# Fused attention and feature layer: work order planned with engine clocks, score bursts of two heads or three places, feature sum moved from TensorE to VectorE

## Chip, cores, metric

One Trainium2 chip, 8 cores. Each core runs the same program on its own 4 of the 32 sequences; no data passes between cores. The metric is the device time of the slowest core in microseconds. The profile is of core 5, the slowest of the profiled execution.

## The reference

For each sequence of 2048 tokens and 1024 channels, in f32, with weights from outside:

```python
x = x + attention(layernorm(x))      # 16 heads of 64, causal, scores / 8, out projection with bias
x = x + features(layernorm(x))
# features: s = x @ Win + bin                      (1024 -> 64)
#           h = relu(s[..., None] * W1 + b1)       (64 -> 64 x 16)
#           g = sum over the 16 of h * W2, + b2    (64)
#           out = g @ Wout + bout                  (64 -> 1024)
```

## The kernel before

**Tiling.** A block i is 512 tokens (4 tiles of 128) of one sequence; 16 blocks, four to a sequence. Keys and values of a sequence stay in SBUF (`s_k`, `s_v`), so a block's heads attend to 4, 8, 12 or 16 key tiles: the first block of a sequence has the least attention work, the fourth the most. The last block of all is split into two halves of 256 queries for its attention (`blocks`, line 44).

**Kinds of work on TensorE** (`tensor`, line 670). Chains of 8 matmuls of 512 columns that fill one PSUM bank: QK (line 736), V, OP (out projection), SC (`x @ Win`), FC (line 762: the sum over 16 with W2 as a matrix `s_fmat`); WO is a single matmul per bank (line 768). A chain's bank must be emptied by VectorE or ScalarE before its next use. S (line 693) is a round of scores for one head: two slots, each 1024 columns of f32 (two banks), made by matmuls of 64 rows that run in pairs on the two halves of the array. A (line 713) multiplies the exponentials of a round with V: 16 matmuls of 65 columns (10 in a head's last round), accumulated in `psO`.

**The other engines.** ScalarE takes the exponential of each slot (line 907), the eight RELUs RE of the features (line 921), the two steps LR of a layer norm's root (914, 916), and in second and third blocks the evictions of QK and V (`on_act`, line 525). VectorE does the remaining evictions, the layer norm statistics LS (844) and normalization LN (858), the division of a head's products (829, 833), the additions of OP and WO to the rows (871), the SC and FC evictions (878, 885). GpSimd multiplies the masks of diagonal tiles (981), adds the out bias to rows (XB, 990) and issues the late weight loads in block 0 (`late_weights`, 940). SyncE issues the DMAs in the order of the steps: rows in (LX, LXR), transposes (T1, T2, CT), q and k rearranged (655 to 661), results out (666).

**PSUM.** `psS` has 6 banks: slots 0 and 1 take four, the last two are either a third slot or the chain banks psF[1] and psF[2] (line 482). psF[0] is a bank of its own, `psO` the last. In fourth blocks (`SLOTS`, 272) the two-slot rounds rotate over three slots and chains use bank 0 only (lines 491 to 517).

**Order.** One list of steps is made by `plan` (288) and each engine walks through it, skipping what isn't its own; it works strictly in that order and waits on semaphores. Block i's rounds are interleaved with chains by `tokens` (142), a list written by hand: V and QK that block i still needs, OP, SC, FC and WO of block i-1, and V and QK of block i+1; layer norms, DMAs and RELUs are hung on the end of chosen chains. Two chain matmuls at a time (`PART`) are taken until TensorE's estimated work (`round_us`) has reached its even share of ScalarE's exponentials. The planner has no clock for VectorE, and none for banks. The last block and the end have their own list (`last_tokens`, 83) and lags (80).

Of the kernel before, what the change touches and what calls it, by code (L numbers as in the profile page):

```python
# [16 lines left out]
NH = 16  # L17
# [9 lines left out]

# [3 lines left out]

Round = namedtuple("Round", "blk i t0 nt h first last slots")
Slot = namedtuple("Slot", "pieces c0 c1 mask")

HALF = (0, 1, 1, 0)

# [6 lines left out]
def slots_of(i, t0, nt):  # L49

    past = 4 * (i % NG) + t0
    out = []
    if nt == 4:
        for k in range(0, past, 2):
            a = HALF[k % 4]
            out.append(Slot(((a, k, 512 * a, 0, 512), (1 - a, k + 1, 512 - 512 * a, 0, 512)), 0, 1024, None))
        out.append(Slot(((0, past, 0, 0, 512), (1, past + 1, 512, 128, 384)), 0, 896, (0, 512, 0)))
        out.append(Slot(((1, past + 2, 256, 256, 256), (0, past + 3, 512, 384, 128)), 256, 640, (256, 256, 0)))
        return out
    q = t0 * 128  # L60
    for k in range(0, past - past % 4, 4):
        out.append(Slot(tuple((HALF[n], k + n, 512 * HALF[n] + 256 * (n // 2), q, 256) for n in range(4)),
                        0, 1024, None))
    if past % 4:
        out.append(Slot(((0, past - 2, 512, q, 256), (1, past - 1, 0, q, 256),
                         (1, past, 256, q, 256), (0, past + 1, 768, q + 128, 128)), 0, 896, (0, 512, 256)))
    else:
        out.append(Slot(((0, past, 256, q, 256), (1, past + 1, 512, q + 128, 128)), 256, 640, (256, 256, 0)))
    return out

def rounds_of(blk, nst):
    i, t0, nt = blocks(nst)[blk]
    slots = slots_of(i, t0, nt)
    return [Round(blk, i, t0, nt, h, n == 0, n + 2 == len(slots), slots[n:n + 2])
            for h in range(NH) for n in range(0, len(slots), 2)]

LATE = 7
LAGS = (("SC", "OP", 7.5), ("FC", "SC", 12.0), ("WO", "FC", 1.0))  # L80

def last_tokens(part, nst):

    st, epi = nst - 1, nst - 2
    C, H = [], []

    def chain(kind, i, a=0, b=0, side=()):
        C.append((kind, i, a, b, 0, list(side)))  # L90

    def ln(i, t):
        return [("LN", i, 1, t), ("T2", i, t, 0)]

    if part == 0:
        for t in range(4):
            chain("V", st, t, 1, [("LXR", epi, t, 0)] + [("XB", epi, t, h) for h in range(2)])
        for u in range(LATE, 8):
            for k in range(2):
                chain("QK", st, u, k)  # L100
# [967 lines left out]
```

## Time and profile before

| | |
|---|---|
| median of 3 runs | 1820.84 us (1820.27 to 1822.57) |
| profiled execution, its own time | 1822.96 us |
| its span on core 5 | 1821.4 us |
| spans of all 8 cores | 1805.6 to 1821.4 us |
| mean granted TensorE clock per core | 0.976 to 0.980 of full |
| instructions | 40868, of them 16002 matmuls |

The span runs from the first to the last instruction of a core. "Busy" is the time in which an engine executes at least one instruction; matmuls overlap, so a step from one start to the next says more than a length. Idle time in brackets stands before the first instruction of a row, with what released it.

### The profile page before, as it was taken

What the parts mean: (1) busy time and instruction counts of PE and PEld (TensorE: products, weight loads), DVE (VectorE), ACT (ScalarE), POOL (GpSimd) and SP (SyncE); (2) the same over time, 40 slices, a digit from 0 to 9 for tenths busy, and PEclk for the clock granted to TensorE, in tenths of its full rate; (3) what the DMA queues carried; (4) which work ended last, traced back from release to release, by engine and by line L of the source; (5) the groups of instructions that cost most, each with busy time, mean ns of one, the idle gap of its engine ahead of it and who ended that gap; (6) DMA issues with size and microseconds to landing.
All of it is one profiled execution on the core that took longest, in us unless ns stands there. A gap on an engine that the chain in (4) does not pass through costs nothing.

```text
span 1821.4 us, 40868 instructions; the slowest of 8 cores (1805.6 to 1821.4 us)
## 1 busy us (share of the span) xinstructions
PE 1668.6 (92%) x16002; PEld 836.8 (46%) x16002; DVE 797.8 (44%) x1673; ACT 1290.5 (71%) x1738; POOL 494.3 (27%) x665
## 2 busy tenths in 40 slices
PE   3779999999899999999999999999999999999875
PEld 1334445445444445445444445445444444545442
DVE  2423545444374534355255534454345443532433
ACT  0235688888936788878946688878964778788892
POOL 0222424122142423113133423213114232413211
PEclk8889999999999999999999999999999999999986
DMA  7675645253164636244244826343237554423113
GB/s 146 108 147 122 125 125 110 53 142 82 56 165 105 166 83 150 56 123 103 44 130 120 195 59 160 85 125 86 49 102 149 139 121 128 91 62 114 29 49 106
DMA packets 332558, 196.22 MB, mean 108 GB/s; under 512 B 289295, under 2 KB 305679, under 8 KB 332368
## 3 DMA queue, kind: packets, MB, share of 16 engines
q1 hardware_dynamic: 326912, 184.64, 41.2%
q0 software_dynamic: 4656, 8.92, 3.3%
q8 instruction: 128, 2.10, 0.5%
q14 instruction: 62, 0.51, 0.1%
q10 hardware_dynamic: 800, 0.05, 0.0%
HBM read 85.00 MB, written 33.55 MB: 65 GB/s over the span
## 4 chain that ended last, share of the span: by engine, by line
PE 66%; ACT 10%; DVE 7%; DMA 5%; issue 5%; SPq 4%; POOL 1%; DVEq 0%; ACTq 0%; POOLq 0%
PE psS L676 23%; PE psF L676 19%; PE psS L707 12%; PE psO L730 11%; ACT s_probs L907 7%; ACT s_ct L921 3%; DVE s_st L844 2%; SPq L655 2%; DVE s_xln L858 2%; DMA s_xr<-x 1%; DMA s_xl<-x 1%; DVE s_xr L871 1%; DMA s_wv<-wv_r 1%; DMA s_xlnT<-s_xln 1%; POOL s_probs L981 1%
## 5 line engine op out<-in xcount | busy, mean ns | idle before, releaser
L907 ACT ACTIVATE s_probs<-psS 128x1024 bf16<-128x1024 f32 (+2 forms) x1280 | 1065.9, 899 | 397.3 <-PE psS L707 393.1
L981 POOL TENSOR_TENSOR s_probs<-s_probs,s_tril 128x256 bf16<-128x256 bf16 x512 | 337.5, 678 | 1227.3 <-ACT s_probs L907 1227.0
L730 PEld LDWEIGHTS psO<-s_v,s_probs 128*128 128x128 bf16 x8704 | 351.7, 98 | 183.9 <-issue 39.9
L730 PE MATMUL psO<-s_v,s_probs 128*128 128x65 bf16 x8704 | 375.2, 194 | 26.2 <-DVE s_combn L833 19.0
L707 PE MATMUL psS<-s_q,s_k 64*128 64x512 bf16 (+2 forms) x1392 | 358.3, 338 | 20.3 <-ACT s_probs L907 13.3
L707 PE MATMUL psS<-s_qx,s_k 64*128 64x512 bf16 (+2 forms) x1392 | 358.1, 338 | 16.4 <-ACT s_probs L907 15.8
L676 PE MATMUL psS<-s_xlnT,s_wqk 128*128 128x512 bf16 x1152 | 288.2, 382 | 3.5 <-DMA s_wqk<-wqk_p 3.1
L676 PE MATMUL psF<-s_xlnT,s_wqk 128*128 128x512 bf16 x896 | 229.7, 385 | 28.3 <-DMA s_xlnT<-s_xln 25.7
L829 DVE RECIPROCAL s_rc<-psO 128x4 f32<-128x4 f32 (+1 forms) x272 | 47.0, 173 | 336.8 <-PE psO L730 336.0
L676 PEld LDWEIGHTS psS<-s_xlnT,s_wqk 128*128 128x128 bf16 x1152 | 102.5, 98 | 151.4 <-issue 45.6
L990 POOL TENSOR_TENSOR s_xr<-s_xr,s_ob 128x512 f32<-128x512 f32 x124 | 142.5, 1168 | 31.2 <-DMA s_xr<-x 31.2
L676 PEld LDWEIGHTS psF<-s_xlnT,s_wqk 128*128 128x128 bf16 x896 | 77.9, 99 | 149.8 <-issue 61.8
L676 PE MATMUL psS<-s_wv,s_xlnT 128*128 128x512 bf16 x536 | 135.2, 389 | 10.4 <-DMA s_wv<-wv_r 10.4
L676 PE MATMUL psF<-s_wv,s_xlnT 128*128 128x512 bf16 x488 | 128.3, 390 | 11.6 <-DMA s_xlnT<-s_xln 10.5
L871 DVE TENSOR_TENSOR s_xr<-psF,s_xr 128x512 f32<-128x512 f32 x135 | 92.2, 683 | 94.6 <-PE psF L676 71.0
L676 PE MATMUL psF<-s_ow,s_ct 128*128 128x512 bf16 x496 | 129.9, 386 | 1.2 <-DMA s_ct<-s_combn 1.0
L676 PE MATMUL psS<-s_ow,s_ct 128*128 128x512 bf16 x528 | 128.9, 382 | 1.2 <-DVE s_xr L871 1.2
L921 ACT ACTIVATE s_ct<-s_xln,s_b,s_w 128x512 bf16<-128x512 f32 (+1 forms) x136 | 99.6, 795 | 25.5 <-DVE s_xln L878 25.5
L833 DVE TENSOR_TENSOR s_combn<-psO,s_rc 128x256 bf16<-128x256 f32 (+1 forms) x272 | 111.2, 409 | 9.4
L707 PEld LDWEIGHTS psS<-s_q,s_k 64*128 64x128 bf16 x1392 | 89.9, 94 | 52.1 <-ACT s_probs L907 23.5
L707 PEld LDWEIGHTS psS<-s_qx,s_k 64*128 64x128 bf16 x1392 | 89.9, 94 | 46.3 <-ACT s_probs L907 25.6
L871 DVE TENSOR_TENSOR s_xr<-psS,s_xr 128x512 f32<-128x512 f32 x113 | 77.0, 685 | 76.6 <-PE psS L676 44.7
(71 smaller groups left out, 1021.4 us busy)
## 6 DMA issues: line engine op xcount, KB each, us to landing
s_xl<-x SPq DMA_DIRECT2D x64, 512.0 KB, 5.1
s_xr<-x SPq DMA_DIRECT2D x64, 512.0 KB, 5.8
out<-s_xr SPq DMA_DIRECT2D x62, 512.0 KB, 3.6
s_qx<-s_q SPq DMA_DIRECT2D x256, 64.0 KB, 2.0
s_k<-s_kst SPq DMA_DIRECT2D x512, 32.0 KB, 1.9
s_wqk<-wqk_p POOLq DMA_DIRECT2D x8, 512.0 KB, 7.7
s_ct<-s_combn SPq DMA_TRANSPOSE x136, 2.7
s_wv<-wv_r POOLq DMA_DIRECT2D x4, 512.0 KB, 8.3
```

Of the source, the lines that this page charges most:

```text
L655: e.dma_start(dst[64 * par:64 * par + 64, :, hd, :], src[64 * hd:64 * hd + 64, (slice(0, 4, 3), slice(1, 3))[par], :]).then_inc(k_in[u], 16)
L676: mm = e.matmul(psF[f][0:rows, 0:mv.shape[-1]], lhs(c), mv, start=c == 0, stop=c == 7, skip_group_check=True)
L707: mm = e.matmul(psS[:, o:o + nq], s_k[lo:lo + 64, ko:ko + 128], q[lo:lo + 64, u * QB + q0:u * QB + q0 + nq], start=True, stop=True, skip_g ...
L730: mm = e.matmul(psO[:, k * 65:(k + 1) * 65], P[:, o:o + 128], s_v[:, (kt * NH + r.h) * 65:(kt * NH + r.h + 1) * 65], start=opening, stop=r ...
L829: w.on(e.reciprocal(rc, ov[:, :, 64:65]), attended, a + 1).then_inc(recipd, 1)
L833: w.on(e.tensor_tensor(dst, ov[:, :, 0:64], rc.broadcast_to([128, nt, 64]), ALU.mult), recipd, head + 1).then_inc(normed, 1)
L844: e.bn_stats(s_st[a][:, b * 12 + h * 6:b * 12 + h * 6 + 6], src[:, h * 512:(h + 1) * 512]).then_inc(stat[a], 1)
L871: w.on(e.tensor_tensor(xr, psF[bank[key]], xr, ALU.add), *filled(key)).then_inc(free[bank[key]], 1)
L907: w.on(e.activation(s_probs[(a % 2) * 2 + j][:, c0:c1], psS[:, o + c0:o + c1], AF.Exp, bias=0.0, scale=0.125), scored, 2 * a + j + 1).then ...
L921: e.activation(s_ct[i % 2][:, a * QB + tk.start:a * QB + tk.stop], s_s[i][:, tk], AF.Relu, bias=s_b1[:, a:a + 1], scale=s_w1[:, a:a + 1]). ...
L981: w.on(e.tensor_tensor(dg, dg, tri, ALU.mult), expd, 2 * a + j + 1).then_inc(masked, 1)
L990: e.tensor_tensor(x, x, s_ob[:, c], ALU.add).then_inc(biased, 1)
```

## The change

Four things are changed together.

- *The plan.* `plan`, `tokens` and `last_tokens` are replaced by a class `Plan`. It keeps a time for TensorE (`now`) and a clock for VectorE, ScalarE, GpSimd and SyncE, charges each operation a duration, and knows when a bank or a place of scores is empty. Chains stand in one list of work (`stage`); the first within 40 whose inputs and bank are ready is taken, one matmul at a time (`PART = 1`). Side work waits in queues by kind and is put into the list when its inputs are there and its engine has come to it. It also picks the bank of each chain, and for each QK and V eviction the engine that would be done first. The exponential E, k and q copies IN and stores ST become steps of their own.
- *Bursts.* A round becomes a burst of one to three slots at fixed places 0, 1, 2 (place 2 is the two chain banks). In first blocks a burst holds two heads: near-diagonal slot of head h, the far-diagonal slots of both heads side by side (768 columns), near-diagonal slot of head h+1. In the fourth blocks of the first three sequences a head has bursts of 3, 3 and 2 slots in place of four of 2. Second and third blocks and the two half blocks keep two slots or their former slots. `attended` counts each slot, so an exponential waits for its own buffer alone.
- *Feature sum.* In blocks 0 to 13 FC is gone from TensorE. VectorE does eight FA (multiply RELU j by its column of W2 and add to `s_acc`, 128x512 f32), SyncE copies the upper 64 partitions to the lower ones (FD), and one FG adds both halves and b2 into `s_g`, for which WO now waits. `s_acc` and `s_s` are the second layer norm's two buffers, so the next block's LN and SC wait for FG. Blocks 14 and 15 keep FC.
- *Late weights* are issued by GpSimd at a burst's scores, two heads' at once, instead of after the masks of a round.

The core of the diff:

```diff
+THREE = (0, 3)
+VECTOR = (0, 1, 2, 3)
+PB = 4
...
+def far_diagonals(h, past):
+
+    return (((h, 1, past + 2, 0, 256, 256), (h, 0, past + 3, 512, 384, 128),
+             (h + 1, 1, past + 2, 256, 256, 256), (h + 1, 0, past + 3, 640, 384, 128)),
+            0, 768, ((0, 256), (512, 128)))
...
+    if past == 0 and 0 in THREE:
+        for h in range(0, NH, 2):
+            out.append([near_diagonal(h, 0), far_diagonals(h, 0), near_diagonal(h + 1, 0)])
+        return out
...
+        else:
+            out += [pairs[0:3], pairs[3:6], diag]
...
+PART = 1
+MM = 0.2183
+LOOK = 40
+GUARD = 0.3
...
+def on_vector(i, nst):
+
+    return i < nst - 2 and i % NG in VECTOR
...
+    QUEUES = ("E", "IN", "CT", "FG", "LR1", "LR0", "LN1", "T2", "FA", "RE", "FD", "LN0", "T1", "LS1", "LS0", "XB", "ST", "LXR",
+              "LX")
+    AHEAD = {"E": 0.9, "CT": 0.1, "RE": 0.6, "LR0": 0.6, "LR1": 0.6}
...
+    def pick_bank(self, length):
+
+        ready, busy = [], []
+        for f in range(3):
+            at = max(self.bank_at[f], self.slot_at[2] if f else 0.0)
+            if f and self.third_soon and self.limit - self.spent < length + GUARD:
+                continue
+            (ready if at <= self.now + 0.02 else busy).append((at, f))
+        if ready:
+            return (max if self.third_soon else min)(ready, key=lambda x: x[1])
+        return min(busy)
...
+    def evict(self, key, fin, both, busy):
+        if both and max(self.clk["ACT"], fin) + 0.65 < max(self.clk["DVE"], fin) + busy + 0.12 + WAIT[self.group]:
+            self.on_act.add(key)
+            return self.run("ACT", 0.5, 0.15, fin)
+        return self.run("DVE", busy, 0.12, fin)
...
+            self.side("RE", "ACT", ("RE", i, j, g), (("SC", i, g, 0),), 0.51 / passes, 0.3)
+        outs = tuple(("PE", ("WO", i - 1, 3, r)) for r in range(2)) if i else ()
+        if on_vector(i, self.nst):
+            for j in range(8):
+                self.side("FA", "DVE", ("FA", i, j, 0), (("RE", i, j, 0),), 0.67, 0.1)
+            self.side("FD", "SP", ("FD", i, 0, 0), (("FA", i, 7, 0),), 0.6, 2.0)
+            self.side("FG", "DVE", ("FG", i, 0, 0), (("FD", i, 0, 0),) + outs, 0.67, 0.1)
...
+            for k in burst_of[n]:
+                product(k)
+            while self.spent < self.limit - PART * MM / 2:
+                if not self.fill():
+                    break
...
+                elif s.kind == "FD":
+                    w.wait_ge(summed, 8 * vectored(i + 1))
+                    w.wait_ge(relud, 8 * (i + 1))
+                    e.dma_start(s_s[i][0:64, :], s_acc[64:128, :]).then_inc(odd_in, 16)
...
+                elif s.kind == "FA":
...
+                        w.on(e.scalar_tensor_tensor(s_acc, relu, w2, s_acc, ALU.mult, ALU.add),
+                             summed, 8 * vectored(i) + a).then_inc(summed, 1)
+                elif s.kind == "FG":
...
+                    w.on(e.scalar_tensor_tensor(s_g[0:64, :], s_acc[0:64, :], s_b2[:, 0:1], s_s[i][0:64, :],
+                                                ALU.add, ALU.add), odd_in, 16 * vectored(i + 1)).then_inc(g_done, 1)
...
+                if s.kind == "E":
+                    c0, c1 = bursts[a].slots[b].c0, bursts[a].slots[b].c1
+                    o = bursts[a].slots[b].place * 1024
+                    k = seq(bursts, a, b)
+                    if k >= PB:
+                        w.wait_ge(attended, consumed[k - PB])
+                    w.on(e.activation(s_probs[k % PB][:, c0:c1], psS[:, o + c0:o + c1], AF.Exp,
+                                      bias=0.0, scale=0.125), scored, k + 1).then_inc(expd, 1)
```

## Rows read from the trace of the kernel before

**Rows 1.** The page, part 1: busy us (share of the span) x instructions.
```profile
PE 1668.6 (92%) x16002; PEld 836.8 (46%) x16002; DVE 797.8 (44%) x1673; ACT 1290.5 (71%) x1738; POOL 494.3 (27%) x665
```

**Rows 2.** By block: start:end, us, busy PE, PEld, DVE, ACT, POOL, clock, DMA, GB/s.
```profile
47.50:152.60 105.10, 80.20 (x501) 36.13 (x500) 34.12 (x73) 32.79 (x55) 30.13 (x48) 0.90 0.71 129
...
504.30:580.90 76.60, 75.16 (x514) 35.58 (x516) 43.72 (x93) 37.95 (x65) 31.41 (x42) 1.00 0.55 130
580.90:677.60 96.70, 94.08 (x833) 46.10 (x832) 45.35 (x97) 72.99 (x105) 30.41 (x40) 1.00 0.50 128
677.60:791.50 113.90, 111.50 (x1152) 56.96 (x1149) 52.58 (x108) 92.84 (x119) 29.17 (x40) 1.00 0.46 111
791.50:927.80 136.30, 128.16 (x1448) 66.14 (x1446) 55.72 (x110) 117.72 (x144) 29.14 (x40) 0.99 0.35 87
...
1640.30:1782.00 141.70, 118.40 (x1607) 70.12 (x1603) 50.88 (x129) 117.95 (x144) 35.39 (x45) 0.94 0.24 71
```

**Rows 3.** Chain of waits in order of time, first block: start, us, what.
```profile
550.00 3.02 PE psS L676 x14
```

**Rows 4.** Timeline of TensorE, block 7: start, us, what, operands, count.
```profile
857.82 0.66 PE L730 MATMUL psO<-s_v,s_probs 128*128 128x65 bf16 x16
858.41 0.39 PE L707 MATMUL psS<-s_q,s_k 64*128 64x512 bf16 x1
...
858.64 0.38 PE L707 MATMUL psS<-s_q,s_k 64*128 64x512 bf16 x1
...
858.95 0.60 PE L676 MATMUL psF<-s_xlnT,s_wqk 128*128 128x512 bf16 x2
```

**Rows 5.** Group of the products, whole span: busy us, mean ns; idle before, releaser.
```profile
L730 PE MATMUL psO<-s_v,s_probs 128*128 128x65 bf16 x8704 | 375.2, 194 | 26.2 <-DVE s_combn L833 19.0 <-POOL s_probs L981 6.7
```

**Rows 6.** Timeline of all engines, end of block 7.
```profile
909.59 1.27 DVE L844 BATCH_NORM_STATS2 s_st<-s_xl 128x6 f32<-128x512 f32 x2
...
912.42 0.64 DVE L871 TENSOR_TENSOR s_xr<-psF,s_xr 128x512 f32<-128x512 f32 x1
...
913.21 0.38 PE L770 MATMUL psF<-s_wout,s_g 65*128 65x512 bf16 x1 [2.01 <-DVE s_xr L871]
...
915.31 1.94 ACT L907 ACTIVATE s_probs<-psS 128x1024 bf16<-128x1024 f32 x2 [1.80 <-PE psS L707]
915.63 2.70 PE L676 MATMUL psF<-s_xlnT,s_wqk 128*128 128x512 bf16 x8
```

**Rows 7.** Stretches of 2 us there, columns as in rows 2.
```profile
912.00:914.00 2.00, 0.62 (x8) 0.37 (x9) 1.92 (x6) 1.50 (x2) 0.00 (x0) 0.97 0.00 0
914.00:916.00 2.00, 2.00 (x19) 0.82 (x17) 0.31 (x1) 0.69 (x1) 0.00 (x0) 0.50 0.31 74
```

**Rows 8.** Groups by line and shape, whole span: busy us, mean ns; idle before, releaser.
```profile
L907 ACT ACTIVATE s_probs<-psS 128x896 bf16<-128x896 f32 x256 | 235.7, 921 | 221.0 <-PE psS L707 219.4
L907 ACT ACTIVATE s_probs<-psS 128x384 bf16<-128x384 f32 x256 | 125.9, 492 | 0.0
L921 ACT ACTIVATE s_ct<-s_xln,s_b,s_w 128x512 bf16<-128x512 f32 x120 | 91.6, 823 | 14.6 <-DVE s_xln L878 14.6
...
L871 DVE TENSOR_TENSOR s_xr<-psF,s_xr 128x512 f32<-128x512 f32 x135 | 92.2, 683 | 94.6 <-PE psF L676 71.0 <-PE psF L770 20.4 <-POOL s_xl L990 2.4
...
L981 POOL TENSOR_TENSOR s_probs<-s_probs,s_tril 128x256 bf16<-128x256 bf16 x512 | 337.5, 678 | 1227.3 <-ACT s_probs L907 1227.0
```

**Rows 9.** Timeline of VectorE and GpSimd, last half block.
```profile
1765.17 0.98 DVE L858 TENSOR_SCALAR s_xln<-s_xl,s_mv,s_rs 128x512 bf16<-128x512 f32 x2
...
1767.07 1.34 DVE L858 TENSOR_SCALAR s_xln<-s_xl,s_mv,s_rs 128x512 bf16<-128x512 f32 x2
...
1767.20 0.93 POOL L981 TENSOR_TENSOR s_probs<-s_probs,s_tril 128x256 bf16<-128x256 bf16 x1 [5.50 <-ACT s_probs L907]
```

**Rows 10.** DMA issues: queue, count, KB each, median us to landing.
```profile
s_qx<-s_q SPq DMA_DIRECT2D x256, 64.0 KB, 2.0
```

**Rows 11.** Timeline of TensorE, block 0: the longest stop.
```profile
113.89 1.44 PE L676 MATMUL psF<-s_wv,s_xlnT 128*128 128x512 bf16 x3 [10.46 <-DMA s_xlnT<-s_xln]
```

More of the change, by code:

```diff
@@ L51, in slots_of, with burst_slots @@
+def burst_slots(i, t0, nt):
     past = 4 * (i % NG) + t0
     out = []
[L53 to L58, printed above, removed]
-        return out
@@ L435, in build_program @@
     nst = nseq * NG
-    steps = plan(nst)
-    rounds = [r for b in range(nst + 1) for r in rounds_of(b, nst)]
+    bursts, tasks = attention(nst)
+    steps, bank, on_act = Plan(nst, bursts, tasks).made()
     with ExitStack() as st:
@@ L519, in build_program @@
-        mask_no = {}
-        for a, r in enumerate(rounds):
-            for j in range(2):
-                if r.slots[j].mask:
-                    mask_no[a, j] = len(mask_no) + 1
-        def on_act(s):
-            return s.kind in ("QK", "V") and s.i % NG in (1, 2) and s.i > 0
+        nth, used = {}, [0, 0, 0]
+        after_chain, after_slot = {}, {}
+        last_third = 0
+        for s in steps:
+            key = s[:4]
+            if s.kind == "S":
+                for j, sl in enumerate(bursts[s.a].slots):
+                    after_chain[s.a, j] = tuple(used[1:]) if sl.place == 2 else (0, 0)
+                    if sl.place == 2:
+                        last_third = seq(bursts, s.a, j) + 1
+            elif s.kind in PSF_KINDS and s.c0 == 0:
+                f = bank[key]
+                nth[key] = used[f]
+                after_slot[key] = last_third if f else 0
+                used[f] += 1
@@ new lines, in build_program @@
+        place_exp, last_exp, mask_no = {}, [0, 0, 0], {}
+        for n, bu in enumerate(bursts):
+            for j, sl in enumerate(bu.slots):
+                place_exp[n, j] = last_exp[sl.place]
+                last_exp[sl.place] = seq(bursts, n, j) + 1
+                if sl.masks:
+                    mask_no[n, j] = len(mask_no) + 1
+        consumed, task_end, parts = {}, {}, 0
+        for k, (n, at) in enumerate(tasks):
+            for j, _ in at.parts:
+                parts += 1
+                consumed[seq(bursts, n, j)] = parts
+            task_end[k] = parts
@@ L821, in vector @@
                 if s.kind == "A":
[L822 to L823 removed]
+                    n, at = tasks[a]
+                    if not at.last:
                         continue
[L825 removed]
+                    nt, head = bursts[n].nt, bursts[n].blk * NH + at.h
                     unit, hd = divmod(head, 2)
```

887 lines of the change are left out of this document (503 added, 384 removed).

## Prediction, made before the change was run

> **What bounds the kernel now.** I read the page's busy shares first, then busy time by block, then the order of matmuls inside a block, and last the places where TensorE stands still. TensorE is busy 92% of the span, ScalarE 71%, VectorE 44%, GpSimd 27% [rows 1]. Cut by blocks of 512 tokens (four per sequence; a cut lies where a block's first scores begin), the shares say more [rows 2]. In a sequence's first block (504.3 to 580.9) TensorE is busy 75.2 of 76.6 us, in the second (580.9 to 677.6) 94.1 of 96.7, in the third 111.5 of 113.9: there it is the bound, and whatever leaves its queue leaves the time. In the fourth (791.5 to 927.8) it is busy 128.2 of 136.3 and ScalarE 117.7: 8.1 us are lost between the two. The first 150 us and the last two half blocks follow other limits: in 47.5 to 152.6 TensorE is busy only 80.2 of 105.1, and in 1640.3 to 1782 ScalarE with 118.0 of 141.7 as much as TensorE with 118.4.
>
> **The change part by part.**
>
> *Feature chain.* In 14 of 16 blocks the FC chain (8 matmuls of 512 columns) goes. 14 chain matmuls took 3.02 us [rows 3], 0.216 each, so a chain is 1.73 us and 14 chains are 24.2. All 14 run in blocks 1 to 14, where TensorE is the bound or nearly: **-24.2**. The bounds are 0 (all of it turns into waiting) and 24.2.
>
> *Fewer bursts.* In the first blocks a burst now holds two heads (8 for 16), in the three full fourth blocks three places (48 for 64): 4 x 8 + 3 x 16 = 80 bursts fewer with the same matmuls. What does a burst cost beside its matmuls? The 16 products begin at 857.82 and the scores at 858.41; by their length of 0.66 [rows 4], less the 0.19 of the last one [rows 5], they step by 0.031, so 0.09 of the 0.59 is the turn to scores. Inside the burst the second pair follows after 0.23, but the next chain only 0.31 after that: 0.08 for the turn back [rows 4]. So 0.17 to 0.18 per burst: 80 x 0.18 = **-14.4**, with bounds of 0 and 15.
>
> *Order planned with engine clocks.* Why are 8 us lost in a fourth block? At its end VectorE does layer-norm statistics from 909.59 on ahead of the addition that empties a bank for WO (912.42); the WO matmul waits 2.01 us for it, the scores behind it in TensorE's queue come late, ScalarE idles 1.80 us for them, and a chain of 8 that then starts takes 2.70 us [rows 6] where 7 x 0.216 + 0.38 = 1.9 is usual; the granted clock in 914 to 916 was 0.50, the 1.2 GHz level, after TensorE had been busy 0.62 of 2 us [rows 7]. A planner that charges VectorE for the statistics and asks whether a bank is free should put another chain there. Three full fourth blocks at 8.1 us lose 24.3. Bounds: 0 and 24.3. I take 60%, **-15**, since some of it is ScalarE being nearly full: with 128.2 - 1.7 - 16 x 0.18 = 123.6 us for TensorE, ScalarE's 117.7 leave 5%, and every burst of three must find three places emptied.
>
> *Feature sum on VectorE.* 112 new FA instructions have no row. The nearest are the addition with two inputs, 128x512 f32, at 0.68 [rows 8], and the SBUF-to-SBUF normalization, 0.49 when two stand together [rows 9]; I take 0.68, the one with two inputs. That is 5.5 us in a block, 76 in all; FG replaces the FC's own eviction. VectorE goes from 44% to 48% of the span, and in a first block from 43.7 to 49 of some 74 us. The cover is that idle time; without it each FA ahead of an eviction holds a bank up to 0.7 us. The WO matmuls now wait for the last RE, one FA, a DMA of 2.0 us (as the small q copies land [rows 10]) and FG, together some 4 us against 2.5 before for the FC chain and its eviction; chains of the next block stand ready to be put between, and the rest of the block's readers (the next layer norm's second buffers, the CT transposes two blocks on) come tens of us later. SP's queue takes 14 more issues of about 0.6 us; behind them stand k and q copies, wanted a head or more later. The additional constant load is one small DMA at the start.
>
> *Third place in the first blocks.* A burst there now takes both chain banks of psS until its last exponential is done. Exponentials of 896, 768 and 896 columns take about 2.4 us (0.92 twice, the middle one between 0.49 and 0.92, less the 0.1 by which neighbours overlap) [rows 8]; products of 0.6 us and one chain of 1.73 us in the remaining bank cover that, if that bank is free. ScalarE does 32 exponentials fewer there, and has 38 us idle in the block, so that brings nothing. For this and for FA ahead of evictions I take **+6**: 1.8 us (2.4 less the products) in 3 of the 32 bursts; bounds 0 and the slower rival below.
>
> *Start and end.* In block 0 TensorE stands still for DMAs, longest for s_xlnT, 10.5 us up to 113.89 [rows 11]. The late weights are now issued two at a burst and ahead of the masks of that burst, and other rows are loaded earlier; but the transposes still wait for block 0's last QK chain and stand behind the same copies on SP's queue. In the last two half blocks ScalarE is as full as TensorE, and FC stays there. I take 0 for both, bounds -12 and +12. Evictions of QK and V are now chosen by clocks between ScalarE and VectorE; that brings nothing while neither is the bound.
>
> **Sum**: -24.2 - 14.4 - 15 + 6 = -47.6 us on the profiled execution (span 1821.4, 1822.96 with what lies around it), so 1775.4; the median of the runs, 1820.84, lies 2.1 lower: **1773**.
>
> **Port between VectorE and GpSimd.** Two normalizations took 0.98 us at 1765.17 and 1.34 at 1767.07, where a mask on GpSimd ran beside them and took 0.93 [rows 9] in place of a mean of 0.68 [rows 8]. So the two engines hold each other up, by 0.36 and 0.25 us. The sum above charges nothing for that to FA. The Trainium skill, "SBUF — State Buffer" (Who interferes with whom), says that a VectorE instruction with two SBUF inputs and a GpSimd instruction that reads SBUF exclude each other for a whole instruction; FA is of that kind, where the additions from PSUM were not. By that rule the sum would be that of the third rival.
>
> **The rivals.**
> 1. *The fourth blocks don't gain* (chance 0.17). Bursts of three in lockstep with ScalarE: the next burst can't finish until the third exponential has ended, so any matmul too many leaves ScalarE idle. For it: ScalarE busy 117.7, and 0.12 us lost on each of 48 bursts would use up the 5.9 us of slack. Against it: before, the loss sat in a few places, not in every burst. The 3 FC chains (5.2) and 48 turns (8.6) in them are then lost as well, with the 15: 1773 + 29 = 1802.
> 2. *Start or end improve too* (0.14). The copies and loads go out by readiness; -12 there, and most of the remaining 9 us in the fourth blocks: 1752.
> 3. *VectorE and GpSimd block each other* (0.10). GpSimd is busy 0.21 of a fourth block and 0.41 of a first [rows 2]; 112 x 0.3 x 0.36 = 12 us on VectorE, in the worst case all passed on through banks and masks: 1785.
> 4. *Slower: chains starve for banks in the first blocks* (0.07). If psF holds an unemptied chain whenever a burst has taken the third place, TensorE waits 2.4 - 0.6 = 1.8 us in each of 32 bursts, and the next chain runs at 1.2 GHz as the one above did (2.70 against 1.9, 0.8 more [rows 6]): 32 x 2.6 = 83, so 1773 - 6 + 83 = 1850. It decides from 1.7 us lost per burst on ((47.6 + 6) / 32). Against it: the planner may pick any bank, and a first block has 9 us between bursts.
> 5. *The change does not do what it says* (0.04): the plan's own figures are off (it charges RE 0.51 us where the row has a mean of 0.82 [rows 8]), later work queues behind it, and what is saved turns into waiting everywhere: about 1820, no change.
> The forecast itself has 0.48, with 1762 to 1788 as its own range.
>
> **How the numbers follow.** Less than 0.2%, 3.6 us, is about what a measurement of this kernel cannot tell from no change. Faster: 0.48 + 0.17 + 0.14 + 0.10 = 0.89; same: 0.03 of rival 5; slower: rival 4 and the rest of 5, 0.08. The range reaches from rival 2 to a little beyond rival 1, 1748 to 1806; outside are rivals 4 and 5 and the edges of the others.
>
> **What would show it.** PE matmuls 112 fewer (16002 to 15890), 112 FA of 0.6 to 0.75 us on VectorE, and exponentials 1248 for 1280. The third block falls from 113.9 to about 112.2, the second by 1.7, the first from 76.6 to about 73.5 with TensorE still over 97% busy; idle time before chains there, released by ScalarE, would be rival 4. The fourth falls from 136.3 to some 126; near 136, with TensorE and ScalarE waiting for each other in each burst, is rival 1. FA lengths well over 0.75, or masks over 0.68 in the mean, are rival 3. Wrong altogether if the blocks that were full do not shrink by their chains.

## The result, and the profile after

The kernel after takes **1808.88 us** in the median of 5 runs (1806.48 to 1813.92), against 1820.84 before: ratio 0.9932 [0.9919, 0.9944]. It is faster, by 12 us where 48 were forecast, and it lies outside the range given.
The head of its page, taken on core 0, answers to [rows 1]:

```profile
span 1807.6 us, 41432 instructions; the slowest of 8 cores (1785.8 to 1807.6 us)
PE 1653.1 (91%) x15890; PEld 787.7 (44%) x15890; DVE 1002.7 (55%) x1963; ACT 1189.0 (66%) x1528; POOL 503.2 (28%) x665
```

112 matmuls are gone, as said. VectorE has gone from 44% to 55% of the span where the forecast had 48: with `WAIT = -0.5` the plan sends nearly every QK and V eviction to VectorE (14 are left on ScalarE, 192 before).

Busy time by block, the same cuts as in [rows 2] (first, second, third and fourth block of the second sequence, then the two halves of the last block up to the last scores, and the tail behind them). From here on "15" and "16" stand for these two halves; all other blocks are counted from 0, so the second sequence is blocks 4 to 7:

```profile
core 0: us, PE busy (x) PEld busy (x) DVE busy (x) ACT busy (x) POOL busy (x), PEclk, DMA share, GB/s
498.00:560.20 62.20, 59.56 (x432) 27.21 (x430) 41.92 (x89) 23.10 (x34) 20.70 (x32) 1.00 0.45 104
560.20:676.10 115.90, 107.05 (x885) 47.82 (x886) 82.07 (x151) 65.51 (x92) 32.72 (x43) 0.97 0.48 131
676.10:787.00 110.90, 109.49 (x1139) 53.39 (x1138) 63.63 (x123) 89.71 (x112) 38.62 (x48) 1.00 0.48 124
787.00:917.80 130.80, 126.05 (x1458) 62.85 (x1456) 63.92 (x123) 118.05 (x144) 30.18 (x40) 1.00 0.36 91
1622.30:1770.50 148.20, 128.01 (x1576) 67.87 (x1575) 51.70 (x129) 120.03 (x149) 26.33 (x37) 0.88 0.18 51
1770.50:1803.00 32.50, 16.96 (x87) 6.91 (x84) 9.98 (x20) 6.10 (x12) 0.67 (x1) 0.69 0.08 18
```

The third block fell by 3.0 us and the fourth by 5.5. The first block fell by 14.4, but the second rose by 19.2: matmuls moved over (514 and 833 before, 432 and 885 now), and in the second TensorE stands still for 8.9 us where it did for 2.6. The two halves of the last block, on which the forecast put nothing, grew. The same cut of the kernel before (core 5; 15 and 16 up to the last scores, then the tail):

```profile
1640.30:1776.40 136.10, 115.45 (x1563) 67.98 (x1561) 48.29 (x124) 115.04 (x140) 34.72 (x44) 0.94 0.22 64
1776.40:1817.10 40.70, 23.60 (x111) 9.22 (x105) 15.12 (x30) 10.68 (x21) 5.19 (x5) 0.68 0.28 92
```

TensorE is idle there for 20.7 us before and 20.2 after: not a wait more. It is *busy* for 12.6 us more. Only some 14 further chain matmuls (3 us) stand in that stretch; the granted clock fell from 0.94 to 0.88 of it, and (1 - clock) x time grew from 8.2 to 17.8 us. The chains are spent early: of the 132 chain matmuls of 15, 104 stand in its first 40 us, where before 64 of 100 did. Behind them TensorE has gaps, and in the stretches below it was granted the lower of its two levels, 1.2 GHz, for part of the time:

```profile
1670.00:1690.00 20.00, 15.24 (x190) 8.42 (x191) 4.87 (x13) 17.59 (x24) 2.79 (x4) 0.76 0.17 39
1720.00:1745.00 25.00, 19.74 (x214) 10.68 (x212) 7.12 (x19) 19.32 (x28) 3.27 (x5) 0.66 0.13 29
```

**The stall of a second block.** The chain of waits around the longest one of block 5, in order of time (start, us, what):

```profile
586.69 5.39 DMA out<-s_xr
...
594.10 5.60 DMA s_xlnT<-s_xln
...
599.79 0.09 DVE s_xln L1076
...
601.13 1.37 DVE s_xln L1076
602.50 0.61 DVE s_xr L1089
603.12 0.05 issue
603.16 3.59 PE psF L890 x8
```

and the timeline of the same place, with idle time and its releaser in brackets:

```profile
594.10 1.45 SPq L837 DMA_TRANSPOSE s_xlnT<-s_xln  x1
...
596.17 1.89 PE L890 MATMUL psF<-s_ow,s_ct 128*128 128x512 bf16 x8
...
597.55 4.67 POOL L1227 TENSOR_TENSOR s_xr<-s_xr,s_ob 128x512 f32<-128x512 f32 x4
...
599.79 2.72 DVE L1076 TENSOR_SCALAR s_xln<-s_xl,s_mv,s_rs 128x512 bf16<-128x512 f32 x2 [5.04 <-DMA s_xlnT<-s_xln]
...
602.43 0.68 DVE L1089 TENSOR_TENSOR s_xr<-psF,s_xr 128x512 f32<-128x512 f32 x1
...
603.16 3.17 PE L890 MATMUL psF<-s_ow,s_ct 128*128 128x512 bf16 x7 [3.37 <-DVE s_xr L1089]
```

Read it backwards. TensorE waits 3.37 us for a bank that an addition on VectorE must empty. The products that it adds were finished some 4 us before it ran, but it stands in VectorE's queue behind two normalizations, and the first of these waits 5.04 us for a transpose to have read its buffer. The transpose was issued at 594.10 and took 5.60 us to land. Ahead of it in SyncE's own queue stood a load that had to wait until a store had landed (5.39 us from its start), and two copies. The plan charges 1.26 + 2.2 = 3.5 us for the transpose. So the plan put the normalizations ahead of the additions at a time when they would be free, they were not, and everything behind them waited. Then the price is paid a second time: TensorE was busy 4.63 of the 8 us before, and the chain ran with the granted clock at 0.71 on average.

```profile
596.00:604.00 8.00, 4.63 (x31) 1.93 (x28) 4.21 (x5) 0.61 (x2) 6.22 (x7) 0.86 0.80 168
604.00:612.00 8.00, 8.00 (x54) 3.20 (x53) 4.98 (x11) 3.24 (x4) 0.34 (x1) 0.71 0.64 182
```

### The profile page after: what moved, and what is told of

Read it like the earlier page. It is cut to its first block, busy times and chain, and to the rows that moved or that the text cites. A ratio compares the mean times of both kernels' runs of the same rounds, so it can differ in the third digit from the quotient of the medians.

```text
span 1807.6 us, 41432 instructions; the slowest of 8 cores (1785.8 to 1807.6 us)
## 1 busy us (share of the span) xinstructions
PE 1653.1 (91%) x15890; PEld 787.7 (44%) x15890; DVE 1002.7 (55%) x1963; ACT 1189.0 (66%) x1528; POOL 503.2 (28%) x665
## 4 chain that ended last, share of the span: by engine, by line
PE 63%; DMA 9%; DVE 8%; ACT 8%; issue 5%; SPq 5%; POOL 1%; DVEq 0%; ACTq 0%; POOLq 0%
PE psF L890 27%; PE psS L920 12%; PE psS L890 12%; PE psO L944 12%; ACT s_probs L1142 5%; DVE s_xr L1089 2%; ACT s_ct L1156 2%; SPq L865 2%; DMA s_xr<-x 2%; DMA s_xlnT<-s_xln 2%; DVE s_st L1062 2%; DMA s_k<-s_kst 1%; DVE s_xln L1076 1%; DMA out<-s_xr 1%; DMA s_ct<-s_xln 1%
## 5 line engine op out<-in xcount | busy, mean ns | idle before, releaser
L920 PE MATMUL psS<-s_qx,s_k 64*128 64x512 bf16 (+3 forms) x1392 | 355.3, 341 | 16.9 <-ACT s_probs L1142 15.7
L890 PE MATMUL psF<-s_xlnT,s_wqk 128*128 128x512 bf16 x1256 | 315.5, 384 | 31.5 <-DMA s_xlnT<-s_xln 27.6
L890 PE MATMUL psS<-s_xlnT,s_wqk 128*128 128x512 bf16 x792 | 192.1, 380 | 2.9 <-ACT s_probs L1142 1.5
L890 PE MATMUL psF<-s_ow,s_ct 128*128 128x512 bf16 x696 | 178.8, 390 | 11.2 <-DVE s_xr L1089 6.8
L890 PE MATMUL psF<-s_wv,s_xlnT 128*128 128x512 bf16 x656 | 167.9, 387 | 19.1 <-DVE s_v L1026 9.7
L890 PEld LDWEIGHTS psF<-s_xlnT,s_wqk 128*128 128x128 bf16 x1256 | 108.0, 98 | 150.1 <-issue 43.6
L1017 DVE TENSOR_SCALAR s_kst<-psF,s_bqk 128x512 bf16<-128x512 f32 x74 | 55.4, 748 | 108.8 <-PE psF L890 108.6
L1026 DVE CAST s_v<-psF 128x512 bf16<-128x512 f32 x82 | 56.6, 690 | 98.1 <-PE psF L890 97.7
L890 PEld LDWEIGHTS psS<-s_xlnT,s_wqk 128*128 128x128 bf16 x792 | 71.1, 98 | 85.7 <-issue 8.9
L1156 ACT ACTIVATE s_ct<-s_xln,s_b,s_w 128x512 bf16<-128x512 f32 (+1 forms) x136 | 101.6, 805 | 8.1 <-DVE s_xln L1095 8.1
L1017 DVE TENSOR_SCALAR s_q<-psF,s_bqk 128x512 bf16<-128x512 f32 x76 | 56.7, 745 | 90.6 <-PE psF L890 90.6
```

Source lines behind the costliest of these rows:

```text
L890: mm = e.matmul(psF[f][0:rows, 0:mv.shape[-1]], lhs(c), mv, start=c == 0, stop=c == 7, skip_group_check=True)
L920: mm = e.matmul(psS[:, o:o + nq], s_k[lo:lo + 64, ko:ko + 128], q[lo:lo + 64, u * QB + q0:u * QB + q0 + nq], start=True, stop=True, skip_g ...
L1017: w.on(e.tensor_scalar(dst, psF[f], bias, None, ALU.add), *filled(key)).then_inc(free[f], 1)
L1026: w.on(e.tensor_copy(dst, src), *filled(key)).then_inc(free[f], 1)
L1156: e.activation(s_ct[i % 2][:, a * QB + tk.start:a * QB + tk.stop], s_s[i][:, tk], AF.Relu, bias=s_b1[:, a:a + 1], scale=s_w1[:, a:a + 1]). ...
```

## The experiments

Each ratio is to the kernel before, run beside it on the chip that this kernel ran on. Microseconds given for a ratio are of 1820.84. The table gives where the time lies: a block runs from its first scores to the next block's, each figure is the median over the cores and then the mean over the blocks of that kind. "Start to block 2" holds blocks 0 and 1, "first + second" is one such pair of the other sequences, "15 + 16" ends with the last matmul.

| kernel | ratio [95%] | start to block 2 | first + second | third | fourth | 15 + 16 |
|---|---|---|---|---|---|---|
| before | 1 | 252.2 | 173.9 | 113.7 | 136.0 | 172.2 |
| after | 0.9932 [0.9919, 0.9944] | 248.4 | 174.7 | 111.4 | 130.9 | 181.1 |
| e3 plan alone | 1.0113 [1.0093, 1.0134] | 264.4 | 170.7 | 113.2 | 139.1 | 180.8 |
| e1 + three places | 1.0016 [1.0004, 1.0028] | 256.4 | 174.2 | 113.6 | 133.1 | 180.3 |
| e2 plan + sum, two places | 1.0240 [1.0217, 1.0262] | 260.4 | 182.4 | 110.9 | 138.7 | 184.2 |
| e4 evictions evenly | 1.0104 [1.0063, 1.0145] | 253.3 | 174.8 | 112.1 | 139.2 | 179.7 |
| e5 sum in 3rd, 4th | 0.9915 [0.9894, 0.9936] | 254.4 | 173.6 | 111.0 | 131.3 | 180.6 |
| e6 mix | 0.9874 [0.9836, 0.9912] | 254.1 | 170.5 | 111.1 | 130.8 | 179.6 |
| e7 RELU charged | 0.9852 [0.9833, 0.9871] | 251.1 | 168.6 | 113.6 | 129.1 | 186.0 |
| e8 transposes charged | 0.9900 [0.9869, 0.9930] | 260.5 | 167.7 | 114.8 | 130.8 | 177.3 |
| e9 e6 + e7 | 0.9819 [0.9797, 0.9841] | 253.8 | 170.2 | 110.1 | 129.1 | 181.5 |
| e10 e6 + e7 + e8 | **0.9786** [0.9766, 0.9806] | 255.9 | 162.0 | 115.2 | 130.5 | 176.2 |
| e11 bias one column | 0.9895 [0.9875, 0.9916] | 245.4 | 173.1 | 110.9 | 130.8 | 181.3 |
| e12 later chains | 0.9971 [0.9957, 0.9986] | 248.6 | 175.1 | 111.9 | 131.0 | 184.0 |
| e13 e7 + e8 | 0.9844 [0.9820, 0.9869] | 257.3 | 166.4 | 113.6 | 130.5 | 179.2 |
| e14 plan alone + e7 + e8 | 0.9992 [0.9977, 1.0006] | 256.1 | 163.0 | 116.9 | 139.1 | 177.8 |

The table's figures are medians over the cores and the ratio goes by the slowest one. So a row's differences to the kernel before add up to the ratio only within some 5 us, and those between two other rows within some 8.

One thing has to be known to read it: an order also moves chains from one block to the next. These are the chain matmuls (WO included) that stand in a block, counted by their weight loads; each is worth 0.216 us.

| | before | after | e3 | e1 | e2 | e7 | e8, e13 | e5, e6, e9 | e10 | e14 |
|---|---|---|---|---|---|---|---|---|---|---|
| first + second | 575 | 544 | 560 | 560 | 544 | 520 | 520 | 560 | 528 | 528 |
| third | 282 | 272 | 280 | 280 | 272 | 290 | 290 | 272 | 296 | 304 |
| fourth | 262 | 272 | 280 | 280 | 272 | 272 | 272 | 272 | 272 | 280 |

So in the kernel after a pair has 31 chain matmuls fewer than before, 15 of them beyond its two FC chains, and is not shorter; a fourth block has 18 more beside its FC chain, worth 3.9 us, and is 5.1 us shorter all the same.

### Taking the three parts apart: e1, e2, e3

```diff
e1:  -VECTOR = (0, 1, 2, 3)   +VECTOR = ()
e2:  -THREE = (0, 3)          +THREE = ()
e3:  both
```

> The changed kernel (1808.9 us) with the feature sum back on TensorE (14 FC chains, no FA, FD, FG). Theory V (VectorE, with the feature sum and nearly all QK and V evictions, holds banks and gives back part of what TensorE saves): 14 x 1.73 = 24 us of matmuls come back but VectorE loses 85 us of work, so only some +10 us, 1815 to 1823. Theory P (the feature sum brings its full 24 us; the loss is in the planned order, with too much work carried from first into second blocks and a worse end): 1830 to 1835.

> The changed kernel with two-slot bursts of one head everywhere; the third place is never used. If the fewer turns bring what was summed (80 x 0.18) and the third place costs nothing: 1823 or a little more, as the fourth blocks also lose the three-slot depth. If the third place starves chains of banks in first blocks: 1800 to 1809.

> Only the planned order: feature sum on TensorE, two-slot bursts. Against the kernel before (1820.8). Theory V: the planned order gives VectorE 190 evictions more, but without FA it can carry them: 1815 to 1830, and this run minus the changed kernel is the sum of the two single parts. Theory P: the order itself is a loss, 1835 to 1850.

Going up from e3, which is the planned order with two places everywhere and the sum on TensorE: the plan alone costs 1.1% (+20.6 us), the bursts then give 0.0097 (-17.7), the sum on top 0.0084 (-15.3). Together -12.4, the measured 12. e3 is on the side of theory P. e1, 3 us over the kernel before, lies just beyond the range of theory V and well short of theory P's. e2 is slower by 44 us, which neither of its expectations had. The parts are not independent: with two places the sum makes it *worse* (e2 against e3, +0.0127), since the pair of first and second block goes from 170.7 to 182.4; with three places that pair does not move (174.2 to 174.7). In the third and fourth blocks the sum gives 2.2 us each, as it should (a chain is 1.73). It gives 8 us more at the start (256.4 to 248.4), where only one of the chains ran; why so much is not shown, and the start varies from 245 to 264 us over the runs.

Where does the plan alone lose? The start is 12.2 us longer and the last block 8.6. The 3.2 us less in each pair and 3.1 more in each fourth block are what the chain matmuls moved between them are worth (15 fewer, 3.2 us; 18 more, 3.9 us). In a fourth block TensorE waits 0.3 us for VectorE, 5.0 before, so these stalls did go; but it waits 6.0 us for exponentials, 2.1 before (medians over the cores). Part of that is not the order: the kernel before rotated over three slots in its fourth blocks, and e3 has two places. With the third place (e1) these waits are 1.4 us.

The sum's price in the pairs is the stall shown above. VectorE's normalizations waited for the first transposes, over the whole run and as a median over the cores, 12.7 us before, 7.8 in e3 and 7.6 in e1, but 28.3 in e2 and 21.6 in the kernel after, the two with the whole sum on VectorE.

### VectorE and its evictions: e4

```diff
-WAIT = (-0.5, -0.5, -0.5, -0.5)
+WAIT = (0.0, 0.0, 0.0, 0.0)
```

> The changed kernel with the planner's preference for VectorE in QK and V evictions (0.5 us) set to 0: 284 of them go to ScalarE in place of 14. Theory V: banks come free sooner in second blocks, 1795 to 1803. Theory P, or exponentials held up behind evictions on ScalarE: 1808 to 1830.

My theory after reading the profile was that VectorE, busy 82 of 116 us in a second block, held the banks too long. It falls: e4 is 31 us slower than the kernel after, more than either expectation had. With 284 evictions on ScalarE VectorE is back at 44% (page of e4: 808.9 us), the second block is as long as it was (pair 174.8), and the fourth goes up by 8 us: between the two engines it is ScalarE that has no room there. The -0.5 keeps ScalarE free for the exponentials, and pays.

```profile
PE 1665.4 (91%) x15890; PEld 793.0 (43%) x15890; DVE 808.9 (44%) x1693; ACT 1348.0 (73%) x1798; POOL 500.4 (27%) x665
785.00:924.10 139.10, 129.79 (x1456) 64.96 (x1456) 53.30 (x107) 126.60 (x160) 31.05 (x40) 1.00 0.34 87
```

The first row is the page's, the second is e4's fourth block (core 0): ScalarE is busy 126.6 us there, 118.05 in the kernel after, and the block is longer by as much.

### Where the sum and the third place pay: e5, e6

```diff
e5:  -VECTOR = (0, 1, 2, 3)             +VECTOR = (1, 2)
e6:  as e5, -THREE = (0, 3)             +THREE = (3,)
     -    if past == 0 and 0 in THREE:  +    if i == 0:
```

> The changed kernel (1808.9 us, ratio 0.993) with the feature sum on VectorE only where it runs in third and fourth blocks (56 FA in place of 112), FC elsewhere. If the sum pays 2 us in each third and fourth block and nothing in first and second ones, where VectorE's queue holds up the rest: 1804 to 1810, the same with half the FA. If it pays alike everywhere (15 us over 14 blocks): 1815 to 1819.

> As the run before, and bursts of two heads only in block 0; the later first blocks have rounds of one head and two places. If the third place costs 3.6 us net in each first and second block together (174.1 against 170.5 us with the sum on TensorE): some 10 us less than the run before, 1794 to 1800. If the fewer turns pay as I summed them (1.4 us a block): 1808 to 1814.

A block's sum is done one block later, so `(1, 2)` puts it in the third and fourth blocks. e5 keeps all of the gain (0.9915, its interval overlaps that of after), as expected: the sums done in first and second blocks and at the start bring nothing on balance. e6 then also gives the first blocks their two-place bursts back, except at the very start, and the pair falls by 3 us to 170.5 with the same chains in it, as expected; the ratios of e5 and e6 have intervals that overlap. e1 against e3 shows the same 3.5 us. Fewer bursts in a first block cost more than the 8 turns saved.

### The plan's own charges: e7, e8

A feature step RE (L1156 on ScalarE) has a mean of 833 ns in the kernel after, and three in a row take 2.21 us, so each next one comes 0.705 us later; the plan charges 0.51. The plan's transposes are charged 3.5 us to landing; the first kind's median is 2.8 and its longest 7.1, and 14 of the 64 take 4.5 us or more (5.60 above). Raising the charge is therefore a margin for the late ones, not a corrected mean.

```profile
L1156 ACT ACTIVATE s_ct<-s_xln,s_b,s_w 128x512 bf16<-128x512 f32 x120 | 93.2, 833 | 0.0
```

```profile
645.42 2.21 ACT L1156 ACTIVATE s_ct<-s_xln,s_b,s_w 128x512 bf16<-128x512 f32 x3
```

```profile
DMA to landing us min/median/max: 2.7/2.8/7.1
```

These are the kernel after's group by shape, a line of its timeline, and the last line of the view of the first transposes.

```diff
e7:  -("RE", i, j, g), (("SC", i, g, 0),), 0.51 / passes, 0.3)
     +("RE", i, j, g), (("SC", i, g, 0),), 0.705 / passes, 0.15)
e8:  -("T1", i, t, 0), (("LN", i, 0, t),) + free, 1.26, 2.2)
     +("T1", i, t, 0), (("LN", i, 0, t),) + free, 1.26, 4.7)
     T2: 1.26, 1.5 becomes 1.26, 3.0
```

> The changed kernel with the plan's charge for a RELU on ScalarE set from 0.51 to the 0.705 that start to start shows. If the scores' waits for ScalarE behind the RELUs (1 to 1.6 us in a second block) come from that: 1802 to 1806. If the plan only moves them: 1807 to 1812.

> The changed kernel with the plan charging the transposes 2.5 and 1.5 us more until they land. If the loss in second blocks (3.4 us of TensorE waiting while VectorE's queue stands behind a normalization that waits for a transpose, and the low clock after it) comes from the plan's too early landing: 4 to 6 us less per second block, 1790 to 1800. If the queue on VectorE is full anyway: 1806 to 1812.

No work is added or taken away; only the order that the plan finds differs, and with it in e8 three evictions that go to ScalarE. e7 takes 0.0080 (15 us) off the kernel after, more than either expectation had. Its pairs are 6 us shorter and its third blocks 2.2 longer, which is mostly moved work: 24 chain matmuls fewer and 18 more, 5.2 and 3.9 us. What it saves are waits. TensorE waited for exponentials 2.7, 1.0 and 1.4 us in a second, third and fourth block of the kernel after, and 1.0, 0.2 and 0.4 in e7 (medians over the cores); the exponentials stand in ScalarE's queue behind the feature steps whose charge was too low. That is some 11 of the 15 us. The waits for transposes stay (19.6 us in all, 21.6 after).

e8 takes 0.0032 off, at the edge of what its interval can tell, and less than was expected. It cuts the waits for transposes from 21.6 to 6.1 us. Of the 7 us that its pairs lose, 5.2 are moved work; the third blocks have it (+3.4), and the start is 12 us longer.

### The corrections together: e9, e10, e13, e14

> The mix of e6 (third place in the first and fourth blocks of a sequence, feature sum on VectorE in the third and fourth alone; in the start block bursts as in e6) with the plan's charge for a feature step on ScalarE at 0.705 us as in e7. If both repair different waits, the two gains add: e6 stands at 0.9874 of the kernel before, e7 took 0.0080 off the kernel after, so 0.979 (about 1784 us), pair of first and second block near 164 us (170.3 less 6), fourth blocks near 129. Rival: both give the second blocks the same slack, which can be won once: then 0.984 to 0.987, pairs 168 to 170 us.

> e9 with the plan's landing times of the two transposes raised as in e8. If the transposes' landing is a wait of its own, pairs fall by 5 us more and the third blocks rise by 4 as in e8: net 0.002 to 0.004 under e9. If all these corrections only make room in the second blocks, it equals e9 or stands above it, since start (+11 us in e8) and third blocks (+4.7 each in e8) then cost more than the pairs give.

> The kernel after with three charges of the plan set to what its own trace shows: feature step on ScalarE 0.705 us (0.51), landing of the first transpose 4.7 us (2.2), of the second 3.0 us (1.5). Theory: the second blocks' waits are what the plan did not foresee, and each correction removes its own: e7 gave 0.0080 and e8 0.0032, added to 0.9932 that makes 0.982; pairs of first and second block near 162 us (174.9 less 6 and less 7), fourth blocks 129. Rival: both corrections hand the same slack to the second blocks, so that it stays at 0.985 as e7, pairs at 167 to 169 us.

> e3 (planned order alone, two places in every block, feature sum on TensorE) with the same three corrected charges. If the wrong charges are what turned the planned order from a gain into a loss, it comes from 1.0113 to 0.998 or below (14 to 20 us less, as e7 and e8 took off the kernel after), with the pairs near 163 us where e3 had 171. If planning this way costs as such with two places (the fourth blocks had a third place in turn in the kernel before, and the end is 8 us longer), it stays above 1.003, with fourth blocks still at 137 to 140 us and blocks 15 and 16 at 177 us or more.

e13 came to 0.9844: two corrections that gave 0.0080 and 0.0032 alone give 0.0088 together. Its interval still reaches down to the 0.982 of their sum, so the ratio alone does not decide; the pair of 166.4, with the same 520 chain matmuls as in e7 and e8 alone, speaks for the rival. On the mix, e9 at 0.9819 lies between the sum of the two gains and the rival's figure. Its pairs did not fall as expected (170.2 for 170.5 in e6); the gain is in the third and fourth blocks. e10 at 0.9786 has 8 us less in each pair and 5 us more in each third block, where 5 and 4 were expected; 6.9 and 5.2 us of that are moved chains, and the intervals of e9 and e10 overlap. e10 is the fastest kernel of the study, 1781.19 us in the median. How long normalizations waited for the first transposes in all, and how often, first in the kernel after (core 0), then in e10 (core 7):

```profile
  DVE s_xln L1076: 21.6, 9
```

```profile
  DVE s_xln L1076: 2.7, 1
```

21.6 us in nine places against 2.7 in one. Over all cores the medians are 21.6 in the kernel after, 8.7 in e9 and 4.4 in e10. The second block shows it (e10, core 7):

```profile
570.00:667.00 97.00, 95.23 (x838) 43.20 (x837) 60.01 (x121) 59.02 (x81) 30.03 (x41) 1.00 0.51 126
```

TensorE stands still for 1.8 us of it, after: 8.9; the clock is 1.00, after: 0.97. The block also has 37 chain matmuls fewer (8.0 of the 19 us).

e14 answers the question that e3 had left: is a planned order bad as such? With corrected charges the plan alone comes from 1.0113 to 0.9992, 22 us. That lies between the 0.998 of the theory and the 1.003 of the rival. The loss is gone, but there is no gain: the fourth blocks stand at 139.1 as in e3, the last block at 177.8 against 172.2 before, as the rival said. The pairs' 163.0 is 7.7 us under e3, 6.9 of it moved chains; what the corrections won is at the start (-8.3), at the end (-3.0) and some 1 us in each pair and 1.5 in each third block.

One rival to all of this was not run: that other charges, right or wrong, would also have found a better order by luck. No run changed charges at random, and e8 raises one beyond its median. For e7 the waits for exponentials speak against luck; for the start, which falls by 8 us here and grew by 12 in e8, nothing does.

### The port: e11

```diff
-                    x = row(i, a)[:, c]
-                    e.tensor_tensor(x, x, s_ob[:, c], ALU.add).then_inc(biased, 1)
+                    x = row(i, a)[:, b * 512:b * 512 + 1]
+                    e.tensor_tensor(x, x, s_ob[:, b * 512:b * 512 + 1], ALU.add).then_inc(biased, 1)
```

> The kernel after with GpSimd's addition of the output projection's bias to the rows cut from 512 columns to one (that bias is left out of the other 511). The plan and the order of steps are the same. It takes away 128 GpSimd instructions of about 1.15 us that stand beside VectorE's normalisations and feature steps. If GpSimd's hold on VectorE were what makes the second blocks long (the port rival), they fall by 3 to 5 us each, 12 to 20 us in all (0.983 to 0.987). My theory, that there the transposes' landing and the plan's charges end the waits: only the one normalisation pair that took 2.7 us in place of 1 gets shorter, and of that 0 to 1.7 us per second block counts: 0.990 to 0.993.

0.9895 [0.9875, 0.9916]: a little under what my theory allowed, and above the rival's 0.983 to 0.987, though the interval nearly touches it. The pair falls by 1.6 us. Of VectorE's operations only the normalizations got shorter, those of the rows from `s_xl` from 73.5 to 67.8 us in all; FA, 78.3 us, did not change:

```profile
L1076 DVE TENSOR_SCALAR s_xln<-s_xl,s_mv,s_rs 128x512 bf16<-128x512 f32 x128 | 67.8, 576 | 23.6 <-DMA s_xlnT<-s_xln 19.0 <-ACT s_rs L1151 4.6
L1106 DVE SCALAR_TENSOR_TENSOR s_xln<-s_ct,s_w,s_xln 128x512 f32<-128x512 bf16 x98 | 78.3, 799 | 18.3 <-ACT s_ct L1156 16.6 <-DVE s_xln L1106 0.3
```

The wait for the transpose is still there (19.0 us). So GpSimd's additions, which the kernel before has too, cost VectorE some 6 to 7 us in all, and the kernel about as much (0.0037, with intervals that nearly meet).

### The end: e12

```diff
-            if i:
+            if 0 < i < nst - 1:
                 self.out_projection(i - 1, i - 1, range(4))
                 self.ffn(i - 1, 0, range(4))
+            elif i:
+                self.out_projection(i - 1, i - 1, range(3))
...
+            self.out_projection(nst - 2, nst - 2, range(3, 4))
+            self.ffn(nst - 2, 0, range(4))
             self.out_projection(nst - 1, nst - 1, range(2))
```

> The kernel after with four of the chains of the last two blocks (the last rows' output projection of the last sequence group but one, its feature scores and its feature sum) planned after block 15 instead of in it: 96 and 128 chain matmuls in blocks 15 and 16, as in the kernel before, in place of 128 and 96. If the lost 8.5 to 9 us of the last two blocks come from chains bunched in block 15, they come back: 173 to 175 us for blocks 15 and 16 together where 181.1 stood, ratio 0.989 to 0.990. Rival: the loss is in the tail itself, which the new order of the epilogue sets: then 180 to 182 us and 0.993.

Neither. Block 15 went back to 63.6 us with the clock at 1.00, and block 16 rose from 103.9 to 120.4: together 184.0. Block 16 up to its last scores:

```profile
1686.80:1772.30 85.50, 72.18 (x824) 38.65 (x824) 29.53 (x71) 67.91 (x84) 15.13 (x20) 0.78 0.26 69
```

A clock of 0.78 over 85.5 us. The tail behind the last scores is 34 us in both, 6 less than before. So the loss at the end is not how many chains stand in which half block, nor the tail; it comes with the low clock. That the chains are used up early is not enough to bring it: in e12 all 96 chain matmuls of 15 stand in its first 40 us, and the 20 us behind them, with TensorE busy for 15.8, kept a clock of 1.00. What makes it fall in 16 stays open, and no run spread the chains more evenly.

## Why the prediction was right or wrong

**Feature chain, -24.2.** Right in the mechanism, too large: -15.3. The chain's 1.73 us show up in each third and fourth block (-2.2 each), 7 of the 14. In the pairs of first and second block, with 6 more, they turn into waiting, the other end of the bounds. The last ran at the start, which is 8 us shorter for no reason that the runs show; so part of the 15.3 is not this term's doing.

**Fewer bursts, -14.4.** Measured -17.7, but not where it was counted. A burst of three scores still steps on to the next matmul after 0.31 us, the turn as reckoned:

```profile
802.32 0.38 PE L920 MATMUL psS<-s_q,s_k 64*128 64x512 bf16 x1
802.54 0.38 PE L920 MATMUL psS<-s_q,s_k 64*128 64x512 bf16 x1
802.85 0.39 PE L890 MATMUL psF<-s_xlnT,s_wqk 128*128 128x512 bf16 x1
```

The fourth blocks gave 6 us each (e3 to e1, with the same chains), twice their 16 turns (2.9). TensorE also stands still there for 4.8 us where it did for 7.3, as it waits 1.4 us for exponentials where it waited 6.0. The pair gave nothing and took 3.5, and the start gave 8.

**Order planned with engine clocks, -15.** This is the step that failed, by 36 us: **+20.6** measured (e3). I took the stalls of the kernel before for what a plan with clocks would remove, and asked nothing of its clocks, nor what a new order does where there were no such stalls. The stalls on VectorE in the fourth blocks did go (5.0 to 0.3 us), but waits for exponentials took their place (2.1 to 6.0), so that the order by itself won nothing there; some of that is e3's missing third slot. The loss is at the start (+12.2) and in the last block (+8.6), where I had put 0. e7 shows that one charge was off and which waits that made; with three charges changed (e14) the planned order alone comes out even. In the kernel after, the fourth blocks reach 130.9 where 126 was forecast, but they hold 3.9 us of chains from elsewhere: at equal work they fell by 9.0 of the forecast 10.

**Third place and FA ahead of evictions, +6.** This term failed too. The bursts took 3.5 us more in each pair, and the sum had no effect there where 3.5 less were due. That is 21 us over three pairs against 6. Where the longest stall was read, it was not the banks as such but VectorE's queue order behind a late transpose, and the low clock after it; with the sum on VectorE these waits grew from 7.6 to 21.6 us.

**Start and end, 0 within 12.** The start is 3.8 us shorter (252.2 to 248.4), the end 8.9 longer. Both lie in the bounds, the start by luck: the plan alone made it 12 us longer, and bursts and sum took 8 each off it. At the end it is the granted clock that cost (0.94 to 0.88), a term that the sum did not have.

**Evictions by clocks bring nothing.** Against the kernel before that holds in the fourth blocks, where no QK or V eviction was on ScalarE either. But the choice is not free, as e4 shows: made evenly it costs 8 us in each fourth block, where ScalarE, busy 118 of 131 us, has no room for them. And it put 178 evictions more on VectorE, the reason why that is busy 55% of the span and not the 48% of the forecast.

**FA 0.68.** The median of 98 FA is 0.75 and their mean 0.80 (799 ns in the row above); the other 14, the first of each sum, only multiply and take 0.48 (6.7 us in all). 78.3 + 6.7 = 85.0 us against 76 forecast: 9 us more on VectorE, a small part of the miss.

**The rivals.** Rival 1 (fourth blocks don't gain) had the nearest number, 1802, but not the mechanism: 5.1 us of the 10 came, and most of the rest is moved work. Rival 3 (port) is real and small (e11, and FA below). Rival 4 (chains starve for banks) isn't seen: TensorE is busy 59.6 of 62.2 us in the first block. Rival 5, which had a chance of 0.04, came nearest in the mechanism: I had seen that the plan charges RE far below its row and took it for a curiosity. It is the largest single correction (15 us in e7). But it did not turn the savings into waiting everywhere: in third and fourth blocks they came.

## What to carry over

An order that a planner works out depends on its durations: before trusting it, hold its charges against the steps of the trace, first those of the operations that stand at the head of a queue or that take a DMA. When two orders are compared block by block, count first what work each block holds; here most of a block's gain was at times a chain that had gone next door. A saving on the busiest engine counts only in stretches where that engine has no waits; in the others ask first what its queue will wait for. And test the parts of a combined change in all their combinations: here the sum on VectorE costs 23 us with two places and gives 15 with three.

## What the runs showed of the hardware

**One late wait is paid twice.** After TensorE had been busy 4.63 of 8 us, the granted clock in the next 8 was 0.71, and the 8 matmuls of the chain took 3.59 us where 1.89 is usual: 1.7 us on top of the wait of 3.37. In 15 and 16 the lower clock cost some 10 us without any more idle time, an estimate from (1 - clock) x time, 17.8 against 8.2. It does not follow every thin stretch: 20 us of e12 with TensorE busy for 15.8 kept 1.00.

**GpSimd first, VectorE waits.** Two normalizations took 2.72 us beside four bias additions on GpSimd that kept their 1.17 each; in [rows 9] a pair took 0.98, and 1.34 beside one mask. The Trainium skill, "SBUF — State Buffer" (Who interferes with whom), says that an operation of VectorE of this kind can enter a mode that uses the port it shares with GpSimd, and that whichever issues first has it for its whole instruction; the trace agrees, with GpSimd's additions unchanged and VectorE's pair 1.7 us longer. Over the whole trace the 178 normalizations with nothing on GpSimd beside them take 504 to 548 ns, and the 13 beside a bias addition up to 1511. By the same section FA, with two inputs from SBUF, would be held up by GpSimd's reads. The trace agrees: the 55 FA with no mask beside them take 741 to 754 ns, and all that are longer are among the 43 that ran beside a mask (mean 862). That adds some 5 us to VectorE in all, where the prediction's third rival had 12. The whole group:

```profile
L1106 DVE SCALAR_TENSOR_TENSOR s_xln<-s_ct,s_w,s_xln x98: 740/752/1209, 216.5 to 1580.6; 128x512 f32<-128x512 bf16 x98
```
